# Second cross attention: inverse sums spread over all partitions, the projection's heads added in PSUM

## The edit

The sums of a unit are now two side jobs of 400 columns each: a matrix of 128 columns of ones is held as weights and the 400 sums stream, so that each sum appears on all 128 partitions. VectorE takes the inverse of the 128 x 400 sums from PSUM and multiplies the stored averages by it in place. In the projection `merged_vo` of a head is held as weights and 400 tokens (four sequences) stream, and all sixteen heads are added in one PSUM bank for each half of the tokens. The result has features on the partitions, so ScalarE copies it to SBUF, TensorE turns it per sequence, and VectorE adds it to `x` with the gate and takes the statistics of the layer norm by halves.

```diff
-def layer_norm(core, link, dst, src, gain=None, shift=None):
+def layer_norm(core, link, dst, src, gain=None, shift=None, measured=False):
     nc, st, mv, rstd = core.nc, core.ln_stats, core.ln_mv, core.ln_rstd
-    for b in range(NB):
-        ins = nc.vector.bn_stats(st[:, b, :], src[:, b, :])
-    link(ins)
+    if not measured:
+        for b in range(NB):
+            ins = nc.vector.bn_stats(st[:, b, :], src[:, b, :])
+        link(ins)
...
         if s == LAG + 1:
-            order.append((s, "sum", 0, 0, -1, 1))
+            order += [(s, "sum", 0, c, -1, 1) for c in range(2)]
         if s == TT + LAG + 1:
-            order.append((s, "sum", 0, 0, 0, 0))
+            order += [(s, "sum", 0, c, 0, 0) for c in range(2)]
         for k in AT_STEP1[s % TT]:
             order.append((s, *JOBS1[k], s // TT, 1 - s // TT))
         if s < TT:
@@ -1154,7 +1155,7 @@
     if first:
         order = [o for o in order if o[4] >= 0]
     if last:
-        order = [o for o in order if o[4] <= 0] + [(STEPS + LAG, "sum", 0, 0, 0, 1, 0)]
+        order = [o for o in order if o[4] <= 0] + [(STEPS + LAG, "sum", 0, c, 0, 1, c) for c in range(2)]
...
+        inverse = sb("x1_inverse", [D, HALF])
...
                         pe.wait_ge(sem("x1_sums_done"), STEPS * n + TT * (unit + 1) + RING)
-                        for h in range(UNIT):
-                            ins = nc.tensor.matmul(bank[0:S, h:h + 1], sums[0:ROWS[0], unit, h * S:(h + 1) * S],
-                                                   ones[0:ROWS[0], :], start=True, stop=True)
+                        ins = nc.tensor.matmul(bank[:, 0:HALF], ones[0:ROWS[0], :],
+                                               sums[0:ROWS[0], unit, HALF * c:HALF * (c + 1)], start=True, stop=True)
                     ins.then_inc(sem("x1_side_ready"), 1)
...
-                        h0 = UNIT * unit
-                        nc.vector.reciprocal(core.inverse[:, bass.ds(n, 1), h0:h0 + UNIT], bank[0:S, 0:UNIT].unsqueeze(1)
-                                             ).then_inc(free, 1)
-                        dve.sem_inc(sem("x1_sums_used"), 1)
+                        h0 = (UNIT * unit + HC * c) * S
+                        mine = averages[:, bass.ds(n, 1), h0:h0 + HALF]
+                        dve.wait_ge(sem("x1_averages_ready"), 4 * n + 2 * unit + c + 3)
+                        nc.vector.reciprocal(inverse[:, :], bank[:, 0:HALF]).then_inc(free, 1)
+                        dve.wait_ge(free, turn + 2)
+                        nc.vector.tensor_tensor(mine, mine, inverse[:, :].unsqueeze(1), ALU.mult
+                                                ).then_inc(sem("x1_normalised"), 1)
+                        dve.wait_ge(sem("x1_normalised"), 4 * n + 2 * unit + c + 1)
+                        if c == 1:
+                            dve.sem_inc(sem("x1_sums_used"), 1)
 
...
 def project_tensor(core, pe):
-
     nc, sem, ps = core.nc, core.sem, core.ps
-    for h in range(H):
-        for c in range(2):
-            i = 2 * h + c
-            if i >= 8:
-                pe.wait_ge(sem("projected_summed"), i - 7)
-            for b in range(4 * c, 4 * c + 4):
-                ins = nc.tensor.matmul(ps[0:S, i % 8, D * (b % 4):D * (b % 4 + 1)],
-                                       core.averages[:, b, h * S:(h + 1) * S], core.merged_vo[:, h, :],
-                                       start=True, stop=True)
-            ins.then_inc(sem("projected_psum"), 1)
+    for c in range(2):
+        for h in range(H):
+            ins = nc.tensor.matmul(ps[:, c, 0:HALF], core.merged_vo[:, h, :],
+                                   core.averages[:, NB // 2 * c:NB // 2 * (c + 1), h * S:(h + 1) * S],
+                                   start=(h == 0), stop=(h == H - 1))
+        ins.then_inc(sem("projected_psum"), 1)
+        if c == 1:
+            turn_projected(core, pe, 0)
+    turn_projected(core, pe, 1)
     pe.wait_ge(sem("projected_added"), 1)
     transpose_x(core, pe, core.xn, 6).then_inc(sem("xT_psum"), 1)
     pe.wait_ge(sem("xT_ready"), XT["projected"])
+def turn_projected(core, pe, c):
+
+    pe.wait_ge(core.sem("projected_ready"), c + 1)
+    for b in range(NB // 2):
+        ins = core.nc.tensor.transpose(core.ps[0:S, 2 + c, D * b:D * (b + 1)],
+                                       core.projected[:, c, b * S:(b + 1) * S], core.ident[:, :])
+    ins.then_inc(core.sem("projected_turned"), 1)
+
+
+def project_halves(core, act):
+
+    for c in range(2):
+        act.wait_ge(core.sem("projected_psum"), c + 1)
+        core.nc.scalar.activation(core.projected[:, c, :], core.ps[:, c, 0:HALF], ACT.Copy
+                                  ).then_inc(core.sem("projected_ready"), 1)
+
+
...
+    project_halves(core, act)
...
     link = chain(core, dve, "vector_steps")
-    for h in range(H):
-        for c in range(2):
-            i = 2 * h + c
-            dve.wait_ge(sem("projected_psum"), i + 1)
-            if h:
-                dve.wait_ge(sem("projected_summed"), i - 1)
-            for b in range(4 * c, 4 * c + 4):
-                product = ps[0:S, i % 8, D * (b % 4):D * (b % 4 + 1)]
-                inverse = core.inverse[:, b, h:h + 1]
-                if h == 0:
-                    ins = nc.vector.tensor_scalar(core.work[:, b, :], product, inverse, None, ALU.mult)
-                else:
-                    ins = nc.vector.scalar_tensor_tensor(out=core.work[:, b, :], in0=product, scalar=inverse,
-                                                         in1=core.work[:, b, :], op0=ALU.mult, op1=ALU.add)
-            ins.then_inc(sem("projected_summed"), 1)
-    dve.wait_ge(sem("projected_summed"), 2 * H)
-    add_gated(core, link, 1, core.work)
-    layer_norm(core, link, core.xn, core.x)
+    for c in range(2):
+        bs = slice(NB // 2 * c, NB // 2 * (c + 1))
+        dve.wait_ge(sem("projected_turned"), c + 1)
+        mine = core.x[:, bs, :].rearrange("s b d -> s (b d)")
+        link(nc.vector.scalar_tensor_tensor(out=mine, in0=ps[0:S, 2 + c, :], scalar=core.gates[0:S, 1:2], in1=mine,
+                                            op0=ALU.mult, op1=ALU.add))
+        for b in range(bs.start, bs.stop):
+            ins = nc.vector.bn_stats(core.ln_stats[:, b, :], core.x[:, b, :])
+        link(ins)
+    layer_norm(core, link, core.xn, core.x, measured=True)
     dve.sem_inc(sem("projected_added"), 1)
...
-        core.ones = core.sb("x1_ones", [128, 1])
+        core.ones = core.sb("x1_ones", [128, 128])
...
-        core.inverse = core.sb("inverse_sums", [S, NB, H])
+        core.projected = core.sb("projected", [D, 2, HALF])
```

## The program it belongs to

```python
probs = jax.nn.softmax(logits, axis=-1)            # 16 heads, 100 x 1444 each
out = jnp.einsum('...hij,...jhk->...ihk', probs, v)
out = out.reshape(out.shape[:-2] + (H * DV,))
return out @ Wo
...
x = x + jnp.tanh(g_xattn[1]) * _L1_xattn_ref(_layernorm(x, axis=-1), ctx_1024, ctx_1024, mask_BxSxS2_bf1, ...)
x = x + jnp.tanh(g_ffn[1]) * _L1_ffn_ref(_layernorm(x, axis=-1), ...)
```

## Baseline

| | us |
|---|---|
| median of three runs | 1400.35 |
| profiled execution, its time and its span | 1392.89, 1391.2 |
| TensorE busy, matmuls | 1182.3 (85%) |
| VectorE busy | 978.0 (70%) |
| ScalarE busy | 700.6 (50%) |
| GpSimd busy | 499.6 (36%) |
| second cross attention, about | 640 to 1236 |
| projection and layer norm, about | 1237 to 1281 |

### One profiled run, no edit

How to read it: one execution, slowest core, us unless ns; L and a number is a source line. 1 busy time by engine, 2 the same in 40 slices (tenths; PEclk the granted TensorE clock), 3 DMA queues, 4 the chain that set the end, 5 groups by cost and what they waited for, 6 DMA issues and landing times. The chain is left out here.

```text
span 1391.2 us, 27987 instructions
## 1 busy us (share of the span) xinstructions
PE 1182.3 (85%) x9960; PEld 793.9 (57%) x9960; DVE 978.0 (70%) x2200; ACT 700.6 (50%) x914; POOL 499.6 (36%) x322
## 2 busy tenths in 40 slices
PE   2857998899899655589999999999999999985897
PEld 1543555455455344266666666666666666675675
DVE  6857555675456444777878788787788788768675
ACT  1221565556556422156666655656565566620564
POOL 6108011101100010045656455565555555660341
PEclk9986899899999877589999999999999999997899
DMA  6003220122100041010101001010100000020010
GB/s 114 3 1 72 55 55 21 37 55 55 35 14 22 2 82 31 1 26 1 27 1 27 1 2 27 1 27 1 28 1 1 1 1 1 2 55 8 16 45 12
DMA packets 65888, 33.63 MB, mean 24 GB/s; under 512 B 28170, under 2 KB 61410, under 8 KB 65762
## 3 DMA queue, kind: packets, MB, share of 16 engines
q1 hardware_dynamic: 64154, 31.30, 10.3%
q10 hardware_dynamic: 1608, 0.62, 0.2%
HBM read 21.78 MB, written 0.41 MB: 16 GB/s over the span
## 5 line engine op out<-in xcount | busy, mean ns | idle before, releaser
L1277 POOL TENSOR_TENSOR x_sums<-x_sums,x_probs 120x800 f32<-120x800 f32 (+1 forms) x176 | 337.3, 1916 | 241.3 <-DVE x_probs_low L1519 240.1
L1432 ACT ACTIVATE x_probs<-psum,x_boost 120x800 f32<-120x800 f32 (+1 forms) x192 | 178.0, 927 | 244.4 <-PE psum L1368 243.3
L1488 DVE CUSTOM_DVE_ANT_0 x_junk<-psum,x_masked 100x480 f16<-100x480 f32 (+1 forms) x384 | 248.7, 657 | 48.6 <-PE psum L1303 38.2
L1519 DVE TENSOR_TENSOR x_probs_low<-x_probs,x_probs_high 120x800 f16<-120x800 f32 (+1 forms) x192 | 227.4, 1185 | 18.2 <-ACT x_probs_high L1438 11.8
L905 ACT ACTIVATE x_probs<-psum 120x800 f32<-120x800 f32 (+1 forms) x192 | 160.8, 837 | 123.4 <-PE psum L831 115.9
L948 DVE TENSOR_REDUCE x_max<-psum 128x1 f32<-128x480 f32 (+1 forms) x312 | 182.2, 650 | 31.8 <-PE psum L791 27.7
L1438 ACT ACTIVATE x_probs_high<-x_probs 120x800 f16<-120x800 f32 (+1 forms) x192 | 167.1, 870 | 6.6
L1303 PE MATMUL psum<-x_context_high,x_queries_high 128*100 128x480 f16 (+1 forms) x384 | 145.3, 383 | 10.8 <-DVE x_max L1488 9.9
L1332 PE MATMUL psum<-x_probs_high,x_values_high 120*128 120x400 f16 (+1 forms) x384 | 128.7, 335 | 1.7 <-DVE x_probs_low L1519 1.7
L1332 PE MATMUL psum<-x_probs_high,x_values_low 120*128 120x400 f16 (+1 forms) x384 | 127.9, 333 | 0.0
L1332 PE MATMUL psum<-x_probs_low,x_values_high 120*128 120x400 f16 (+1 forms) x384 | 127.7, 332 | 0.0
(11 more groups left out here) (237 smaller groups left out, 1998.3 us busy)
## 6 DMA issues: line engine op xcount, KB each, us to landing
context<-in_ctx SPq DMA_DIRECT2D x16, 480.0 KB
x_keys<-x_keys_high SPq DMA_DIRECT2D x64, 90.2 KB, 2.1
context<-in_ctx SPq DMA_DIRECT2D x16, 242.0 KB
x_keys<-x_keys_low SPq DMA_DIRECT2D x32, 90.2 KB, 2.1
expert_up<-in_L_ffn_w SPq DMA_DIRECT2D x9, 256.0 KB, 2.9
expert_down<-in_L_ffn_w SPq DMA_DIRECT2D x9, 256.0 KB, 3.2
x_mask_raw<-in_mask_BxSxS_bf SPq DMA_DIRECT2D x8, 141.0 KB
raw_Wq<-in_L_xattn_Wq SPq DMA_DIRECT2D x1, 512.0 KB, 4.6
```

Of the source, the lines that this page charges most:

```text
L1277: ins = pool.tensor_tensor(dst, dst, src, ALU.add)
L1432: nc.scalar.activation(halves(probs[0:r, s % RING, :], HALF), ps[0:r, 2 * (s % 2):2 * (s % 2) + 2, 0:HALF], ACT.Exp, bias=boost[0:r, 0:1], ...
L1488: nc.vector.tensor_tensor_reduce(junk[:, scratch, 0:w], bank[0:S, 0:w], masked[0:S, u, o:o + w], 1.0, -3.0e38, ALU.add, ALU.max, mx[:, a, ...
L1519: nc.vector.tensor_tensor(plow[0:r, s % HALF_RING, :], probs[0:r, s % RING, :], phigh[0:r, s % HALF_RING, :], ALU.subtract).then_inc(sem(" ...
```

## On the chip

Change in run time: +7.1%.

The changed kernel takes 1494.44 us, the median of ten runs, against 1396.59 us of the kernel before in ten runs beside it: 1.0711 times as long, with a 95% interval of 1.0652 to 1.077. The forecast of 1417 us had the right side and about a fifth of the loss: it lies 20 us above the time before, and 98 us came.

What follows compares the result with a forecast made beforehand. The prediction took TensorE to set the pace in the second cross attention's units and VectorE in the projection. 1400 + 24 (units) - 6 (projection) = 1418 us; it predicted 1417 us, range 1389 to 1441.

Steps and rivals of the forecast that it cites:

- The room of VectorE: Second cross attention: TensorE sets the pace, VectorE has 6.7 us of room per unit against +5.5 us of added work.
- the term of 24 us for sixteen units: Second cross attention: 1 to 2 us lost per unit as TensorE waits for VectorE's burst, sixteen times: +24 us.
- The length of a unit: Second cross attention: about 595 us, sixteen units of 37 us, with 75 us read as two units.
- The inverse: VectorE in each unit: an inverse for 400 columns takes 2.3 us, at 5.5 ns a column, twice a unit.
- The scaling: VectorE in each unit: multiplying the averages by the inverse takes 0.57 us, as a 128x400 subtraction does, twice a unit.
- The blocked banks: Early in each unit: the burst holds both side banks and precedes the score maxima that free them, so TensorE waits.
- The projection: After the units: 39.0 us becomes 33, with 4.5 us for the last unit's inverses and scalings ahead of it: -6 us.
- The opposite case, 1391 us: Units: inverse streams in 0.57 us, the 2.1 us burst fits VectorE's room; projection gains about 9 us, less about 1.5.

## Review

### Why the prediction had the side right and the size wrong

The main cause of the loss: VectorE takes the inverse of 128 x 400 sums in 2.65 us, twice in each of the sixteen units (a unit is eight heads of one sequence), 84.8 us in all, and does so in a part of the unit in which it already works nearly back to back. Its busy time in fifteen units rose by 86.1 us and the units by 102.8 us. With only this work (the inverses and the multiplications) added to the kernel before, in tiles that nothing else uses and with no PSUM bank held, the kernel took 1502.94 us against 1395.12.

**The room of VectorE was read as an average; this step failed.** The forecast took TensorE as the pace of a unit and gave VectorE 6.7 us of room in it, so that of 5.5 us of added work only 1 to 2 us would be lost. The room was there, but not where the work was put, as one burst of 6.9 us a unit. From the step after the sums on, VectorE of the kernel before was busy for 15.39 of 16.19 us, with the maxima of the next unit's scores, and TensorE for 16.14: both engines were full. At the burst's place there was one wait of 1.44 us; most of the rest of the room lay some 20 us later, 4.5 of 11.9 us, as the kernel before shows in one unit (VectorE's busy time is the third after the length):

```profile
722.28:747.28 25.00, 23.98 (x142) 15.89 (x141) 22.47 (x56) 13.08 (x16) 14.00 (x8) 1.00 0.01 1
747.28:759.20 11.92, 11.55 (x74) 8.28 (x73) 7.42 (x16) 7.72 (x10) 8.22 (x4) 1.00 0.35 76
...
729.08 0.66 DVE L1488 CUSTOM_DVE_ANT_0 x_junk<-psum,x_masked 100x480 f16<-100x480 f32 x1 [1.44 <-PE psum L1303]
```

A burst ahead of a stretch without slack is not absorbed in it. With the two halves of the work three steps apart, and TensorE's clock at 0.97, fifteen units took 85.4 us longer than before for 83.8 us more of VectorE's busy time: one for one, 5.7 us a unit where 1 to 2 had been taken. In the sum, the term of 24 us for sixteen units came out as 107: 102.8 us in fifteen and 4.2 in the last one up to its sums. (The length of a unit was off too: the units begin at 602 us and not at 640, and 75 us are less than two of them. Fifteen have a mean of 40.06 us and not 37.2, with 7.1 us of room by the same average, so this doesn't change the step.)

**The slow restart of TensorE was left out.** In the burst TensorE stands still for up to 2.7 us at a time, and the next step runs at a mean granted clock of 0.60, so for the most part at the lower of the two levels (1.2 and 2.4 GHz): two products of 400 columns take 0.87 us, 5.4 us later 0.50. VectorE then waits for TensorE's products, and a step takes 5.68 us where 3 are usual. With the same work split into two bursts three steps apart, the granted clock of the stage was 0.97 instead of 0.93 and fifteen units were 17.4 us shorter. So of the 102.8 us some 85 are VectorE's work and some 17 go with the clock; the split also moved half of the work, so this division is an estimate from the two stretches. The Trainium skill, "TensorE: Matmul & The Clock Gate", section "HAM oscillation — how this bites in real kernels", tells of a kernel in which each tile starts cold again because TensorE waits for a transfer ahead of it; the trace agrees in the pattern, with VectorE's burst in the place of the transfer and the clock at 0.60 after it.

**The inverse was sized nearly right.** 2.3 us were worked out from 8 and 16 columns; 2.65 us were measured, 0.35 us too little, 32 times 11 us. The scaling was forecast at 0.57 us and took 0.575. The Trainium skill, "VectorE: DVE Perf Modes", section "First, the fixed hardware budget", says that the inverse runs as an iterated division with a repeat count of 8; the trace agrees in that it isn't an ordinary stream: 2.65 us against 0.57 us for a copy of the same size.

**The blocked banks were named as part of the reason; they are a small one at most.** The forecast had TensorE wait because the burst stands ahead of the score maxima and because the sums hold both side banks; the first is enough. With the same work added to the kernel before, whose bank is free again after an inverse of 0.2 us, TensorE was idle for 80.0 us of fifteen units (87.9 in the changed kernel, 25.3 before), the units took 96.3 us longer than before instead of 102.8, and the kernel took 1502.94 us. It is the order of VectorE's own work that holds TensorE up.

**The projection came out as forecast.** Forecast were 39 us falling to 28.5 and 4.5 us for the last unit's inverses ahead of it, a net gain of 6 us. Measured were 39.0 falling to 27.7 us; from the last unit's sums to the projection's first product the time rose from 3.0 to 8.7 us, so the net gain is 5.7 us. With the new projection alone, and the division by the sums left out, the kernel took 1383.82 us against 1395.12, 11.3 us less.

**The opposite case, 1391 us, rested on an inverse that streams as fast as a subtraction.** A copy in its place did stream so (0.57 us), and the kernel still took 1424.82 us: even the cheap form of the burst lost 2.7 us a unit, in part because the multiplications behind it grew from 0.575 us to 1.06 and 1.20 us on average.

What stays open: where the work was moved to the last step of the unit and the first of the next, half of the loss was left (3.40 us a unit; the kernel took 1455.01 us). How much of that belongs to the queries that queue behind it there, and how much to the idle time that was too short, was not separated.

### What to carry to other kernels

Before putting work on an engine, read its idle time in the very steps where the work will stand, and in the steps that follow, not over the whole period: of 6.7 us of room per unit only 1.4 us lay here where the work was put, and the unit grew by as much as VectorE's work. Work that is cheap on a narrow shape (an inverse of 100 x 8 takes 0.2 us) should be priced per column before it is spread over all partitions, where it becomes 32 times 2.65 us. A gain at the end of a kernel (11 us once) is to be weighed against what prepares it in every turn of the loop (6.85 us on average, fifteen times).

### What the runs showed of the hardware that was not expected

The multiplication of two SBUF tiles of 128x400 took 0.575 us in the changed kernel, and 1.06 and 1.20 us on average in the two groups of the kernel with a copy in place of the inverse. In the timeline of that kernel one takes 1.84 us while GpSimd adds:

```profile
750.76 1.84 DVE L1511 TENSOR_TENSOR averages<-averages,x_inverse 128x400 f32 x1
...
750.29 1.87 POOL L1279 TENSOR_TENSOR x_sums<-x_sums,x_probs 121x800 f32<-121x800 f32 x1 [1.01 <-DVE x_probs_low L1527]
```

It ends 0.44 us after GpSimd's instruction, a little less than its own length. With the long inverse, GpSimd's addition was over before the multiplication began (it then waited 8.49 us for its next work), and nothing met. The Trainium skill, "SBUF — State Buffer", section "SBUF: two separate sides", says that a VectorE instruction with two SBUF inputs and a GpSimd instruction that reads SBUF take turns at a shared port pair and block each other for a whole instruction; the two lines agree. So the shorter instruction lost part of its gain by moving the next one under GpSimd's: of 66.6 us saved in the inverses (84.8 to 18.2), the multiplications took 19.0 us back (13.8 + 4.6 to 28.9 + 8.5).
